# A wait for the scatters of the group ahead, in front of each group of output scatters of the last mixture

### What is the reference?

```python
def _L3_ffn_ref(x, switch_w, switch_b, w1, b1, w2, b2):
    ...
    t = x.reshape(-1, d)
    logits = t @ switch_w + switch_b
    route_prob = jax.nn.softmax(logits, axis=-1)
    route_prob_max = jnp.max(route_prob, axis=-1)
    routes = jnp.argmax(route_prob, axis=-1)
    out = jnp.zeros_like(t)
    for e in range(n_experts):
        h = jax.nn.gelu(t @ w1[e] + b1[e])
        y = h @ w2[e] + b2[e]
        mask = (routes == e)[:, None]
        out = jnp.where(mask, y, out)
    out = out * route_prob_max[:, None]
    return out.reshape(b, s, d)
...
x = x + jnp.tanh(g_ffn[3]) * _L3_ffn_ref(_layernorm(x, axis=-1), ...)
```

### What does the change do?

Ahead of the first output scatter of a group, GpSimd now waits until all scatters of the group before it have landed; ahead of the very first group, until all row scatters of the second half have landed. Nothing else differs.

```diff
             def scatter_outputs(g):
                 loaded, rows_ = sorted_group(g)
                 pool.wait_ge(*loaded)
+                if g:
+                    pool.wait_ge(s_ys[(g - 1) % YS], scattered((g - 1) % YS, g))
+                else:
+                    pool.wait_ge(s_sc[1][1], HT * 16)
                 for t in range(group_size(1, g)):
                     pool.wait_ge(*q.ye(outputs_before(g) + (t + 1 if g >= SINGLE else 1)))
                     nc.gpsimd.indirect_dma_start(out, bass.IndirectOffsetOnAxis(rows_[:, t, D:D + 1].bitcast(I32), 0),
```

### What does the profiler show before the change?

How to read it: one execution, slowest core, us unless ns; L and a number is a source line. 1 busy time by engine, 2 the same in 40 slices (tenths; PEclk the granted TensorE clock), 3 DMA queues, 4 the chain that set the end, 5 groups by cost and what they waited for, 6 DMA issues and landing times. The chain is left out here.

```text
span 1106.5 us, 22118 instructions
## 1 busy us (share of the span) xinstructions
PE 928.8 (84%) x7691; PEld 751.1 (68%) x7691; DVE 736.4 (67%) x1613; ACT 659.2 (60%) x1581; POOL 622.8 (56%) x697
## 2 busy tenths in 40 slices
PE   2799998993898987777898999999999886485885
PEld 2577776673888977556676767777777664375885
DVE  6899993732456576789998875555555778263563
ACT  2767776441554655777688776655666564353673
POOL 0577875356672254588787764555544565426443
PEclk9999999996998998999999999999999998688998
DMA  9970000012221231110000000001300000203000
GB/s 243 305 218 1 1 1 1 5 41 70 82 82 56 79 95 52 32 32 22 11 2 2 1 2 1 1 2 54 119 2 1 1 1 20 77 18 103 33 28 29
DMA packets 62288, 53.30 MB, mean 48 GB/s; under 512 B 7491, under 2 KB 54979, under 8 KB 61988
## 3 DMA queue, kind: packets, MB, share of 16 engines
q1 hardware_dynamic: 55588, 38.33, 12.1%
q0 software_dynamic: 6592, 13.58, 4.0%
HBM read 33.14 MB, written 21.99 MB: 50 GB/s over the span
## 5 line engine op out<-in xcount | busy, mean ns | idle before, releaser
L2213 POOL TENSOR_TENSOR ring<-ring,mx 128x1024 f32<-128x1024 f32 x85 | 162.2, 1914 | 99.7 <-DVE mx L2089 99.5
L1278 ACT ACTIVATE pT<-psS,b1copy 128x128 f32<-128x128 f32 x468 | 132.7, 374 | 111.0 <-PE psS L1221 78.8
L1965 ACT ACTIVATE pT<-psT 128x512 f32<-128x512 f32 x192 | 114.5, 597 | 124.2 <-PE psT L1815 121.0
L1221 PE MATMUL psS<-ring 128*128 128x128 f32 x936 | 134.8, 291 | 21.1 <-DVE ring L1346 13.5
L1815 PE MATMUL psT<-ident,ring 128*128 128x128 f32 x768 | 123.1, 283 | 21.2 <-ACT pT L1965 10.5
L1221 PEld LDWEIGHTS psS<-ring 128*128 128x128 f32 x936 | 123.7, 206 | 24.2 <-DVE ring L1346 14.9
L1815 PEld LDWEIGHTS psT<-ident,ring 128*128 128x128 f32 x768 | 85.1, 143 | 67.2 <-issue 35.7
L1343 DVE COPY ring<-w 128x512 f32 x117 | 53.5, 457 | 105.8 <-PE psO L1231 30.7
L2081 DVE TENSOR_TENSOR ring<-psS,bias 128x1024 f32<-128x1024 f32 x96 | 112.6, 1215 | 7.3 <-PE psS L1804 5.7
L2089 DVE TENSOR_REDUCE mx<-ring 128x16 f32<-128x1024 f32 x96 | 112.2, 1208 | 0.0
L1449 POOL DMA_INDIRECT xrows<-sorted_y,rows x64 | 68.0, 1063 | 68.3 <-DMA sorted_y<-pT 36.0
(11 more groups left out here) (323 smaller groups left out, 2138.6 us busy)
## 6 DMA issues: line engine op xcount, KB each, us to landing
w<-w_dram SPq DMA_DIRECT2D x34, 256.0 KB, 6.0
sorted_x<-late SPq DMA_DIRECT2D x18, 256.0 KB, 3.9
ring<-sorted_x SPq DMA_DIRECT2D x18, 256.0 KB
sorted_y<-pT SPq DMA_DIRECT2D x17, 256.0 KB
sorted_z<-blank_dram SPq DMA_DIRECT2D x2, 1584.0 KB, 9.9
x<-sorted_z SPq DMA_DIRECT2D x5, 264.0 KB, 3.7
xnT<-sorted_z SPq DMA_DIRECT2D x5, 264.0 KB
ctxz<-ctxz_dram SPq DMA_DIRECT2D x1, 1056.0 KB, 5.9
```

The costliest lines, as they stand in the source:

```text
L1221: mm = nc.tensor.matmul(psS[:, j % 2, f * P:(f + 1) * P], wcopy[:, j % 4, 0, f, :], xgT[:, s, t * P:(t + 1) * P], start=True, stop=True)
L1278: op = nc.scalar.activation(hs[:, j % 2, f, :], psS[:, j % 2, f * P:(f + 1) * P], func, bias=b1copy[:, j % 4, f:f + 1])
L1965: nc.scalar.activation(pT[:, u % 2, 4 * h:4 * h + 4, :].rearrange("p a q -> p (a q)"), psT[:, :], ACT.Exp).then_inc(s_pT, 1)
L2213: nc.gpsimd.tensor_tensor(rows_, rows_, mx[:, u % 4, 0:NH].rearrange("p h -> p h ()").broadcast_to([P, NH, SK]), ALU.subtract).then_inc(s_ ...
```

### How long did it take before?

| | us |
| --- | --- |
| median of 3 runs | 1113.92 |
| lowest, highest | 1113.41, 1117.36 |
| the profiled execution: its own time | 1108.27 |
| the profiled execution: its span | 1106.5 |
| in the span: first and last output scatter (L1502) start | 1009.59, 1098.17 |
| busy in the span: PE, DVE, ACT, POOL | 928.8, 736.4, 659.2, 622.8 |

### Faster or slower?

Change in run time: -0.72%.

| | before | after |
| --- | --- | --- |
| median of 12 runs, us | 1110.46 | 1103.00 |
| lowest and highest, us | 1107.61, 1117.36 | 1101.31, 1105.87 |
| ratio to before, 95% interval | | 0.9928 [0.9909, 0.9948] |
| profiled execution, us (its span) | 1108.27 (1106.5) | 1105.35 (1103.6) |
| VectorE's last output ends, us of the span | 1097.89 | 1082.02 |

The kernel is 0.72% faster. The two profiled executions are 2.9 us apart, the medians 7.5: the profile of before fell near the low end of its runs, that of after near the high end of its own.

A forecast was written before the change was run, and what follows sets the result against it. The prediction took the compute engines, not GpSimd, to pace the last mixture. An estimated 2 to 4 us regained beside the loads, less 0.3 us at the end, made about 2.5 us gained: 1111.5 us, range 1105 to 1117.

The forecast's parts named there:

- Step one: At 1010 to 1024, ScalarE's 7.83 us idle is code loading behind loads and scatters; fewer scatters return 2 to 4 us.
- Step two: At the output scatters' end, only the last group's wait counts: some 1.1 us of delay shrink to about 0.3 us.
- compute engines pace the kernel before: In the last mixture, compute engines set the pace; GpSimd idles for VectorE, 6.27 us ahead of the fourth group.
- Its rival: A held-back scatter group meets a later code load, costing another 4 us or so: 1118 us; no separate chance given.

### Why was the prediction wrong?

**What was gained, and by what.** The prediction forecast 1111.5 us with a range of 1105 to 1117; it was 1103.0, against 1110.46 before. Of the 8.5 us between forecast and time, 3.5 lie in the starting point, since the forecast counted from 1113.92, the median of three runs, where twelve gave 1110.46; the other 5 are gain that it didn't see. The main cause of the gain: long series of indirect scatters, issued by GpSimd without a pause, held up the signals by which TensorE tells ScalarE and VectorE that it has finished, and the new waits break these series into bursts of four. In the profile VectorE's last output came 15.9 us earlier (1082.02 instead of 1097.89). With the same tiles stored by SyncE and no output scatter at all these idles vanished and the kernel, which then leaves the rows in sorted order, took 0.9636 of the time before. With one wait for the loads and then 23 scatters in a row, ScalarE stood idle for 19.22 us, and TensorE's semaphore was counted up 16.55 us after the last matrix multiplication that it stands for had started. Wherever a series of 15 or more was left, at the loads or behind them, the median ratio stayed within 0.4% of the time before.

**Step one: "code that has to come in through the same DMA engines".** This was the step that failed first. The place was right, an idle of ScalarE of 7.83 us beside the loads, but a wait that ends on "remote" was read as code loading and as contention with the loads, worth 2 to 4 us. Neither was it. The Trainium skill, Runtime: NRT & Kernel Launch, section Instruction fetch mechanics, says that an engine's code is refilled in 16 KiB blocks over a DMA queue of its own. The page of the profile before agrees in size for one instruction queue, 62 packets and 1.02 MB; the packets of the other one, 46 and 0.38 MB, are half as large. But with the one wait for the loads, the hold of 19.22 us ended at 1048.93 with no packet of either instruction queue starting between 1013 and 1052, and with no load beside it. The cost lay in the series of scatters, at the loads and behind them, so VectorE got back 15.9 us in the profile and not 2 to 4. That was still not all: with SyncE's stores it was 27.6 us. The time fell, as forecast, but not for the reason that the forecast gave, and so its direction bears out nothing of this step.

**Step two: "Only the last group counts", some 0.3 us at the end.** This failed too, and hid most of the gain: 13.0 of the 15.9 us were lost there. The extra wait of a group was sized from a burst's wait further ahead, 1.69 us for 0.30, so 1.4 us; measured it is 2.03 for 0.30, or 1.7 us, and 4.26 us more (4.56 for 0.30) ahead of the group that waits while the loads run. The Trainium skill, DMA: Bandwidth & Descriptors, section Anatomy of one DMA — SWDGE (gpsimd) path, gives about 2.0 us fixed and the bytes at 436 GB/s for a DMA that GpSimd issues, an estimate of 2.15 us for 64 KB. The trace is near it: the last signal of a scatter came 2.27 us after its start (1076.15 and 1078.42). The next group's first scatter started 0.75 us later, 3.0 us after the start of the one that it waited for. The size was a small error. The larger one was to set these waits against a GpSimd that idles for VectorE's outputs. Once TensorE's signals came in time, VectorE ran ahead of GpSimd, and GpSimd needed 6.8 to 7.0 us a group: its last scatter was issued 13.2 us after VectorE's last output (1095.26 and 1082.02). Of the 15.9 us 2.9 reached the end of the profiled pair; the medians, of more executions, are 7.5 us apart.

**What held.** The prediction said that compute engines pace the kernel before, and that what they win is what counts: they did, up to the point where the waits made GpSimd the slower one. Its rival, a held-back group that meets a later code load and costs another 4 us, didn't come: the time fell.

**What is open.** The runs show what brings the holds and, for most, what ends them, not what is held inside the chip. Starts of matrix multiplications are recorded and their ends modelled, so it can't be told whether TensorE was late in finishing the last one or only its signal was. Nor does any run separate what about the scatters does it: stores by SyncE differ from them in the issuing engine, in being plain and not indirect, and in the order of the rows.

### What carries over to other kernels?

In kernels like this one, look at GpSimd when other engines wait on "remote" for TensorE's finished work: line up the restarts with the ends of GpSimd's series of indirect DMAs. Break a long series into short bursts, but count what a pause costs, since a chain of scatters with 2 us of wait for every four can become the new end; and pausing in one place alone only moves the series to where GpSimd catches up. Where rows needn't be scattered, let another engine's queue store them.

### What did the runs show of the hardware?

- TensorE's signals were held by GpSimd's series of indirect scatters: longest idles of ScalarE on them were 19.2 us beside 23 scatters in a row, 7.8 to 9.5 us beside 15 or 16, 4.5 to 5.4 us beside seven, 2.4 us beside bursts of four, none beside bursts of two.
- It was TensorE's signals and not all: with 23 scatters in a row TensorE's semaphore was counted up 16.55 us after the start of the tile's last matrix multiplication, against 0.29 us where nothing holds it (1014.27 and 1014.56 after the change); VectorE's was counted up 0.01 us after the end of a copy inside the same series.
- The holds often end when the series pauses: 1.75 us after the start of the last of 23 scatters, and after the change 1.50 to 1.95 us after the last scatter of a burst of four, six times. Inside a long series some end earlier (with only the first three groups waiting, at 1047.55, with the last scatter at 1048.14), and with the first group alone waiting one ended 3.4 us after the last scatter.
- Plain stores of the same bytes from SyncE's queue, with the rows in sorted order, brought none of it, at 64 KB each and 1.6 us from issue to landing in the profile.
- TensorE's granted clock fell with its idling: 0.69 of full speed over 1008 to 1030 in before, 1.00 in after. In before one tile's first layer took 2.08 us at the lower of the two levels, 1.2 GHz (from 1015.06, with 0.50 granted), and 1.06 us at the higher, 2.4 GHz (from 1029.37).
